# A graph transformer layer: context products per group inside the turns, gains and biases applied at the eviction

**Trace summary.** How to read it: one execution, slowest core, us unless ns; L and a number is a source line. 1 busy time by engine, 2 the same in 40 slices (tenths; PEclk the granted TensorE clock), 3 DMA queues, 4 the chain that set the end, 5 groups by cost and what they waited for, 6 DMA issues and landing times.

```text
span 2054.8 us, 23842 instructions
## 1 busy us (share of the span) xinstructions
PE 1724.0 (84%) x7224; PEld 1307.5 (64%) x7224; DVE 1124.7 (55%) x3113; ACT 557.9 (27%) x1311; POOL 967.2 (47%) x977
## 2 busy tenths in 40 slices
PE   0377879999887999997788999996879999777877
PEld 0255667777675777776666777775757777633356
DVE  7798443545432366675444666656355554556532
ACT  0023313333241332321212323231321122054502
POOL 2587777777777414444314333335054444323212
PEclk9988879999987999999979999998899999889969
DMA  4010000000100101123102111113021112400001
GB/s 160 7 56 2 12 2 2 2 2 3 46 22 2 39 16 60 59 62 117 61 23 62 55 47 51 48 54 128 1 72 55 57 57 68 60 1 0 0 5 58
DMA packets 47417, 84.04 MB, mean 41 GB/s; under 512 B 20662, under 2 KB 31050, under 8 KB 46218
## 3 DMA queue, kind: packets, MB, share of 16 engines
q0 software_dynamic: 32656, 56.25, 9.9%
q1 hardware_dynamic: 14650, 26.42, 3.7%
HBM read 74.54 MB, written 8.07 MB: 40 GB/s over the span
## 4 chain that ended last, share of the span: by engine, by line
PE 67%; DVE 19%; issue 6%; ACT 5%; DVEq 1%; POOL 1%; DMA 0%; SPq 0%; ACTq 0%; POOLq 0%
PE P L889 16%; PE P L875 16%; PE P L901 7%; PE P L719 6%; PE P L755 4%; PE P L823 4%; DVE AGG L1394 3%; PE P L693 3%; PE P L1050 2%; DVE ST L1208 2%; ACT UT L1161 2%; DVE XH L1236 2%; ACT QS L1124 1%; PE P L815 1%; PE P L948 1%
## 5 line engine op out<-in xcount | busy, mean ns | idle before, releaser
L622 POOL DMA_INDIRECT MSG<-support_rows,REC x416 | 407.7, 980 | 671.4 <-PE P L901 563.6
L606 POOL DMA_INDIRECT edge_records<-REC x392 | 393.0, 1003 | 124.2 <-issue 123.3
L875 PE MATMUL P<-big,W 128*128 128x250 f32 (+1 forms) x1280 | 353.8, 433 | 0.1
L889 PE MATMUL P<-W,UT 128*125 128x256 f32 x1600 | 353.3, 380 | 0.7 <-DVE X L1252 0.6
L889 PEld LDWEIGHTS P<-W,UT 128*125 128x125 f32 x1600 | 300.6, 188 | 48.2 <-issue 3.3
L875 PEld LDWEIGHTS P<-big,W 128*128 128x128 f32 x1280 | 236.4, 192 | 103.8 <-issue 5.8
L1394 DVE TENSOR_TENSOR AGG<-P,AGG 125x256 f32 x416 | 176.1, 423 | 210.9 <-PE P L901 117.6
L901 PE MATMUL P<-MSG,HOT 128*125 128x256 f32 x832 | 210.9, 399 | 49.6 <-DVE AGG L1394 44.3
L1138 ACT ACTIVATE UT<-P,B 128x375 f32<-128x375 f32 (+1 forms) x320 | 166.8, 521 | 302.8 <-PE P L875 302.7
L901 PEld LDWEIGHTS P<-MSG,HOT 128*125 128x125 f32 x832 | 162.1, 197 | 87.7 <-issue 51.8
L1252 DVE TENSOR_TENSOR X<-P,X 125x512 f32<-125x512 f32 (+1 forms) x120 | 71.0, 600 | 178.9 <-PE P L889 142.3
(11 more groups left out here) (224 smaller groups left out, 2141.8 us busy)
## 6 DMA issues: line engine op xcount, KB each, us to landing
W<-in_w SPq DMA_DIRECT2D x8, 1024.0 KB
MSG<-support_rows,REC POOLq DMA_INDIRECT x416, 2.8
edge_records<-REC POOLq DMA_INDIRECT x392, 2.1
AGG<-in_x SPq DMA_DIRECT2D x1, 3125.0 KB
support_rows<-QZ SPq DMA_DIRECT2D x5, 625.0 KB
out<-X SPq DMA_DIRECT2D x5, 625.0 KB
WVO<-in_w_vo SPq DMA_DIRECT2D x4, 512.0 KB
WQK<-in_w_qk SPq DMA_DIRECT2D x4, 512.0 KB, 3.7
```

Source lines behind the costliest of these rows:

```text
L606: pool.indirect_dma_start(rec_d, bass.IndirectOffsetOnAxis(ap=REC0[:, e, 3:4].bitcast(I32), axis=0), REC0[:, e, :], None).then_inc(sent[i] ...
L622: pool.indirect_dma_start(MSG[:, n % UNIT, :], None, sup_d, bass.IndirectOffsetOnAxis(ap=REC3[:, n, 0:1].bitcast(I32), axis=0)).then_inc(s ...
L875: mm = pe.matmul(WIDE[j % 2][:, 0:tiles * T], W1[:, k, j * 128:(j + 1) * 128], KX[:, k, span(g * GW + off * T, tiles * T)], start=(k == 0) ...
L889: mm = pe.matmul(pair_bank(f"down{h}", n)[0:T, i * D:(i + 1) * D], UT[h][:, j, at], W2[:, j, :], start=(j == 0), stop=(j == FB - 1))
```

**Old kernel.**

| | before |
|---|---|
| median time, us | 2049.51 |
| the profiled execution's time, us | 2056.74 |
| its span, us | 2054.8 |
| TensorE (PE) busy | 1724.0 us, 84% |
| VectorE (DVE) busy | 1124.7 us, 55% |
| ScalarE (ACT) busy | 557.9 us, 27% |
| GpSimd (POOL) busy | 967.2 us, 47% |
| mean granted TensorE clock | 0.921 |

**Reference program.**

```python
xn = _layernorm(x, axis=-1)
x = x + _L0_gnn_ref(xn, W, src, dst, edge_weight) + _L0_mix_ref(xn[None], ...)[0]
x = x + _L0_ffn_ref(_layernorm(x, axis=-1)[None], ...)[0]

def _linear_attn(x, Wq, Wk, Wv, Wo, bo):
    q = softmax(split(x @ Wq) * scale, axis=-1)
    k = softmax(split(x @ Wk) * scale, axis=-2)      # over all nodes
    v = split(x @ Wv)
    context = einsum('bhnd,bhne->bhde', k, v)
    out = einsum('bhnd,bhde->bhne', q, context)
    return out.transpose(0, 2, 1, 3).reshape(b, n, dm) @ Wo + bo

for i in range(DEPTH):                               # DEPTH = 4
    h = _layernorm(x, ln1_g[i], ln1_b[i])
    x = x + _linear_attn(h, Wq[i], Wk[i], Wv[i], Wo[i], bo[i])
    h = _layernorm(x, ln2_g[i], ln2_b[i])
    x = x + (gelu(h @ W1[i] + b1[i]) @ W2[i] + b2[i])
```

**Change tried.**

- The norm's gain and bias are applied by ScalarE when it evicts the transposed rows (`affine`), one instruction for each half of the features. `prep_qk`, `prep_biases`, `prep_m` and `spread_b` are gone, and so is the copy `fetch_q`.
- The softmax of the keys is kept as a running one: `kmax` follows each group's keys, each group's context product goes to a PSUM bank and is added to GN in SBUF by VectorE, with the sum so far scaled by exp of the change of the maximum.
- `context` of group g-1 stands in the turn, after the last down product and `norm_c` of group g+1; that of the last group stands between the layers. `turn_q` moves from the end of the turn to the place before `attend`. The product has the keys as the stationary side now, and GN is transposed in `fold`.
- In the front one norm of the input serves the graph convolution and the first layer (`calc_0`, `norm_0`), and keys, queries, support, softmax and context follow one another group by group.
- The query softmax reads the maximum and subtracts it straight from PSUM.
- The edges are spread over the turns in other numbers. Loops over groups on the chip are unrolled, and the finish reads S without a copy on GpSimd.

```diff
-HEAD_E = [0, 0, 4, 4]
-TURN_E = [[0] * NG, [0, 0, 8, 8, 8], [6] * NG, [6] * NG]
-TAIL_E = [0, 6, 6, 0]
+HEAD_E = [0, 0, 6, 6]
+TURN_E = [[0] * NG, [0, 0, 0, 8, 8], [8, 8, 8, 8, 8], [8, 6, 6, 6, 2]]
+TAIL_E = [0, 4, 4, 0]
...
         if back:
+            stage["kmax"](g - 1)
             stage["soften"]()
-        if front:
-            stage["fetch_q"](g + 1)
-        edges(1)
+        edges(sets >= 4)
         stage["down"](g, 0)
-        edges(1)
-        if front:
-            stage["attend"](g + 1)
-            edges(8)
-            stage["calc_c"](g + 1)
-        elif sets:
-            edges(8)
-        stage["down"](g, 1)
-        edges(1)
+        edges(sets >= 5)
         if back:
             stage["turn_q"](g - 1)
         if front:
-            stage["norm_c"](g + 1)
+            stage["attend"](g + 1)
+            edges(sets >= 8)
+            stage["calc_c"](g + 1)
+        else:
+            edges(sets >= 8)
+        stage["down"](g, 1)
+        edges(sets >= 6)
+        if front:
+            stage["norm_c"](l, g + 1)
+        if back:
+            stage["context"](l + 1, g - 1)
...
-    def layer(l, more):
-        sets = TURN_E[l]
-        for g in range(0, NG - 1):
-            stage["context"](g)
-
-        stage["soften"]()
-        stage["prep_biases"](l)
-        stage["turn_q"](NG - 1)
-        stage["context"](NG - 1)
-        stage["prep_m"]()
-        if more:
-            stage["spread_b"](l + 1)
-        stage["fold"]()
-        stage["fetch_q"](0)
-        if more:
-            stage["prep_qk"](l + 1)
...
+    for g in range(NG):
+        stage["keys"](g)
+        stage["queries"](g)
+        stage["kmax"](g)
+        stage["support"](g)
+        if g + 1 < NG:
+            stage["norm_0"](g + 1)
+        stage["soften"]()
+        if g + 2 < NG:
+            stage["calc_0"](g + 2)
+        stage["turn_q"](g)
+        stage["context"](0, g)
...
             stage["keys"](NG - 1)
+            stage["kmax"](NG - 1)
             stage["queries"](NG - 1)
+            stage["context"](l + 1, NG - 1)
+            edges(TAIL_E[l] >= 4)
+            stage["soften"]()
+            stage["turn_q"](NG - 1)
...
+            # TensorE
+            def context(l, g, xh):
+                keys_ = KK[g % 2]
+                def turn(i):
+                    turn_free(i)
+                    bank = turn_bank(c, i)
                     for k in range(KC):
+                        mm = pe.transpose(bank[0:T, k * 128:(k + 1) * 128], keys_[:, k, i * T:(i + 1) * T], ident[:, :])
+                    mm.then_inc(sem["t_ready"], 1)
+                def add(m, i):
+                    pe.wait_ge(sem["t_done"], c("t_done") + i + 1)
+                    return pe.matmul(pair_bank(c, 0)[:, m * D:(m + 1) * D], KT[:, i, m * 128:(m + 1) * 128], xh[:, i, :],
+                                     start=(i == 0), stop=(i == G - 1))
+                pe.wait_ge(sem["kexp"], c("kexp") + 1)
+                turn(0)
+                turn(1)
+                pair_free(0)
+                for i in range(G):
+                    add(0, i)
+                    if i + 2 < G:
+                        turn(i + 2)
+                for i in range(G):
+                    mm = add(1, i)
+                mm.then_inc(sem["row_ready"], 1)
...
+            # ScalarE
+            def affine(out_, bank, l, first, tiles, gain, bias):
+                for k in range(KC):
+                    ins = act.activation(out_[:, k, first * T:(first + tiles) * T], bank[:, k, :], ACT.Identity,
+                                         bias=column(l, bias, k), scale=column(l, gain, k))
+                ins.then_inc(sem["t_done"], 1)
...
+            def context(l, g):
+                p = g % 2
                 act.wait_ge(sem["kmax_ready"], c("kmax_ready"))
+                if g:
+                    act.activation(AL[:, p, :], DM[:, p, :], ACT.Exp)
                 for k in range(KC):
+                    ins = act.activation(KK[p][:, k, :], KK[p][:, k, :], ACT.Exp, bias=NM[:, p, k:k + 1], scale=QSCALE,
+                                         accum_out=KS[:, p, k:k + 1])
+                ins.then_inc(sem["kexp"], 1)
+                wait(act, sem["row_ready"], c("row_ready"))
                 for i in range(G):
+                    act.wait_ge(sem["t_ready"], c("t_ready") + i + 1)
+                    act.activation(KT[:, i, :], turn_bank(c, i)[0:T, 0:D], ACT.Copy).then_inc(sem["t_done"], 1)
...
+            # VectorE
+            def kmax(g):
+                p = g % 2
+                dve.wait_ge(sem["wide_done"], c("wide_done"))
+                step(dve.tensor_reduce(MX[:, :], KK[p], axis=AX_X, op=ALU.max))
+                if g == 0:
+                    dve.tensor_scalar(NM[:, p, :], MX[:, :], -QSCALE, None, ALU.mult).then_inc(sem["kmax_ready"], 1)
+                else:
+                    step(dve.scalar_tensor_tensor(NM[:, p, :], MX[:, :], -QSCALE, NM[:, 1 - p, :], ALU.mult, ALU.min))
+                    dve.tensor_tensor(DM[:, p, :], NM[:, p, :], NM[:, 1 - p, :], ALU.subtract).then_inc(sem["kmax_ready"], 1)
```

More of the change, by code:

```diff
@@ L1 @@
-from contextlib import ExitStack, contextmanager
+from contextlib import ExitStack
 import concourse.bass as bass
@@ L52 @@
 COUNTS = {
[L53 to L69, removed]
+    "calc_a": {"xa_ready": G},
+    "calc_c": {"xc_ready": G},
+    "norm_a": {"t_ready": NP, "t_done": NP},
+    "norm_c": {"t_ready": NP, "t_done": NP},
+    "support": {"row_ready": NP, "sup_done": NP, "sup_stored": 16},
+    "keys": {"wide_ready": 2 * KC, "wide_done": 2 * KC},
+    "kmax": {"kmax_ready": 1},
+    "queries": {"row_ready": NP, "row_done": NP, "qz_ready": 1},
+    "soften": {"qe_ready": 1, "qn_ready": 1},
+    "turn_q": {"t_ready": NP, "t_done": NP},
+    "context": {"kexp": 1, "t_ready": G, "t_done": G, "row_ready": 1, "row_done": 1},
+    "fold": {"gn_ready": 1, "gt_ready": 1, "gs_ready": 1, "cm_ready": 1, "cm_done": 1, "m_ready": 1, "ms_done": 1},
     "attend": {"row_ready": NP, "row_done": NP},
@@ L106, in over @@
             for sem, n in COUNTS[stage].items():
[L107 to L132, removed]
+                self.at[sem] += n
 def wait(eng, sem, value):
-    if not isinstance(value, int) or value > 1:
+    if value > 0:
         eng.wait_ge(sem, value)
@@ L168, in layers, with edges, turn @@
-def layers(eng, c, stage):
+    return {**idle, "up": lambda l, g, part: c.over(f"up{part}"), "down": lambda g, h: c.over(f"down{h}"),
+            "edges": lambda p: c.over(f"edges{p}"), "sorted": lambda: None, "calc_0": lambda g: c.over("calc_a"),
+            "norm_0": lambda g: c.over("norm_a")}
+def layers(stage):
     half = [0]
-    def add_edges(sets):
-        if sets:
+    def edges(needed=True):
+        if needed:
             stage["edges"](half[0])
             half[0] = 1 - half[0]
-    def turn(g, front, back, sets):
-        def edges(least):
-            add_edges(sets >= least)
+    def turn(l, g, sets):
+        front, back = g < NG - 1, g > 0 and l < LAYERS - 1
@@ L237, in layer @@
         stage["attend"](0)
-        add_edges(HEAD_E[l] >= 4)
+        edges(HEAD_E[l] >= 3)
         stage["calc_c"](0)
-        add_edges(HEAD_E[l] >= 2)
-        stage["norm_c"](0)
+        edges(HEAD_E[l] >= 4)
+        edges(HEAD_E[l] >= 5)
+        edges(HEAD_E[l] >= 6)
+        stage["norm_c"](l, 0)
         for g in range(NG):
-            if l == 1 and g == 2:
+            if l == 1 and g == FIRST_EDGES:
                 stage["edges_first"]()
-            turn(g, g < NG - 1, g > 0 and more, sets[g])
+            turn(l, g, TURN_E[l][g])
@@ L272, in layers @@
[L272 to L277, removed]
-        stage["soften"]()
[L279 to L285, removed]
-    stage["keys"](NG - 1)
-    stage["kmax"]()
-    stage["turn_q"](NG - 2)
-    stage["queries"](NG - 1)
-    stage["open"]()
@@ L292, in layers @@
-    for l in range(LAYERS):
-        layer(l, l < LAYERS - 1)
+            stage["context"](l + 1, NG - 1)
+            edges(TAIL_E[l] >= 4)
+            stage["soften"]()
+            stage["turn_q"](NG - 1)
+FIRST_EDGES = 3
+assert sum(HEAD_E + TAIL_E + sum(TURN_E, [])) * HU == NCH, sum(HEAD_E + TAIL_E + sum(TURN_E, [])) - NCH // HU
 def gps_layer(nc, x, src, dst, ew, w_gnn, w_qk, w_vo, w_1, w_2, cols, b_o, b_2, w_fx, w_xt, w_slice,
@@ new lines, in load_vo, with load_1, load_2 @@
+            def load_vo(l):
+                wait(sp, sem["m_ready"], c("m_ready"))
+                sp.dma_start(WVO[:, :, :], w_vo[l]).then_inc(sem["w_vo"], 16)
+                sp.dma_start(BO[:, :], b_o[l:l + 1, :]).then_inc(sem["w_vo"], 16)
+                c.over("load_vo")
+            def load_1(l):
+                wait(sp, sem["wide_ready"], c("wide_ready"))
+                sp.dma_start(W1[:, :, :], w_1[l]).then_inc(sem["w_1"], 16)
+                c.over("load_1")
+            def load_2(l):
+                wait(sp, sem["row_done"], c("row_done"))
+                sp.dma_start(W2[:, :, :], w_2[l]).then_inc(sem["w_2"], 16)
```

(216 more changed lines are left out.)

658 lines of the change are left out of this document (266 added, 392 removed).

**After the run.** New time over old: 1.0207, so slower.

The changed kernel takes 2092.34 us (median of 4 runs, 2088.66 to 2093.75) against 2049.64 us before (four runs by then): a ratio of 1.0207, 95% interval 1.0189 to 1.0226. It is 42.7 us slower. The profiled execution after has a span of 2091.8 us, 37.0 us above the profiled one of before.

What follows compares the result with a forecast made beforehand. TensorE in program order was taken to bound the kernel; three passages netting 15 to 30 us, an even front and a few us from unrolled slices and the finish summed to about 27 us less: 2022 us, range 1965 to 2066.

Steps and rivals of the forecast that it cites:

- TensorE in program order bounds the kernel: Turns of layer 0 and passage to layer 1: TensorE busy 233.59 of 240 us and 86.89 of 110 us.
- The passage between two layers: From last residual add to next up product, about 100 us after layer 0: expected to shrink by 35 to 40 us.
- The terms named for it: Passage: four contexts at 6.8 us, folding 5.50 and 2.07 us, other work about 14 us removed; about 8 us added.
- the price of a context in a turn: Each turn taking on a context: 5.7 us plus a wait of about 2 us; four turns give back 31 us.
- net gain per passage: Passage saving less what the turns give back: 5 to 10 us, over three passages 15 to 30 us.
- the front even: Front: saving one of two input norms and its transposes was taken to offset serialised softmax, transposes and context per group.
- The prediction's case for the other side: Front chain stalls TensorE 8 us in five groups, turn waits double to 4 us: about 2070 us; slower, chance 0.28.
- The rest of the kernel, behind the last layer: Unrolled slices and the finish without copies: a few us of gain.

**Why the prediction was wrong.**

The forecast was 2022 us, 27 us faster, in a range of 1965 to 2066; measured were 2092.34 us, 42.7 us slower.

The main cause of the loss: two pieces of ready work stand on ScalarE behind work that isn't ready, and TensorE, which bounds the kernel, stands with them. In the nine turns that hold a context product the exponentials of the keys are queued behind the second norm's evictions; moving only those exponentials ahead took the kernel from 2092.3 to 2058.2 us. In the front the evictions of the query transposes are queued behind the write of X, the residual rows, for a later group; moving only that write took it to 2063.7 us. With both moved it takes 2028.4 us, 0.9898 of the kernel before.

Point by point:

- That TensorE in program order bounds the kernel was right: what the two moves give back are its waits in the turns and the front with the lower clock behind them, and the two gains add up (34.1 and 28.6 us alone, 63.9 us together).
- The passage between two layers (from the last residual add to the next up product) was to shrink by 35 to 40 us, 105 to 120 us over three. They shrank by 31.3, 28.8 and 22.7 us, 82.8 together. The terms named for it (27.3 us of products and about 14 us of other work gone, about 8 us added) give 33 us, or 41 if the 7.6 us of products for the biases are not among the 14. They were sized for four contexts out of five, but the contexts of two groups stay in the passage: that of the last group, and that of the group before it, which follows the last down product of the layer. Why the second and third passage shrank less isn't shown.
- **The step that failed first** was the price of a context in a turn, put at 5.7 us plus a wait of about 2 us, 31 us for four. A turn of layer 0 with one grew from 53.4 to 64.7 us, 11.3 us, and the turns of all layers together by 119.7 us where 93 (three times 31) had been forecast. The wait and its reason, the exponentials behind the second norm's evictions on ScalarE, were seen and nearly right in size, 2.77 us. What was missed is that TensorE runs slower behind it (mean granted clock 0.64 over the next 4.7 us), and that 5.7 us are the products alone: the transposes of the keys come on top, 42.5 us over 20 groups in the kernel before, 2.1 us each. Even with the exponentials early, the context with its transposes and waits takes 7.02 us of a turn, not 5.7. So the net gain per passage, put at 5 to 10 us, was a loss of 5.9 us for layer 0. With both ScalarE moves that layer and its passage take 343.8 us against 348.4 before, a gain of 4.6 us; but over all layers the turns then take 1.7 us more than the passages give, so the forecast gain of 15 to 30 us isn't there even without the waits.
- **The second step that failed** was to call the front even. It takes 16.4 us more. The prediction's case for the other side had a stall of 8 us in each of five groups, from the chain of queries, softmax, transposes and exponentials. Such a stall is there (in the second group 6.5 us for the softmax and 2.2 us for the exponentials), but it stays when the write of X is moved, and the front then ends at 296.5 us, 12.7 us ahead of the kernel before. What tips the front is that write, which has no reader there: 8.4 to 11.1 us in each of three groups. What pays for the stall that is left (the one norm less, or something else) was not tested.
- The rest of the kernel, behind the last layer, was put at a few us of gain; it is 16.3 us shorter. Which of its parts gave that (unrolled loops, two banks for the transposes, no copies on GpSimd) was not tested.
- The order of ScalarE's queue was read for the turns, and its wait priced; in the front it was not, so the write of X was missed. The case for the other side, about 2070 us, had waits in the turns doubled to 4 us and the stall of the front's chain; the waits were 2.8 us, and the write of X was not in it.

What stays open: layers 1 and 2 hold edge sets in other numbers (54 before and 56 after in the two together), so their +17.3 and +64.2 us can't be divided exactly into contexts and edges. The products of the edges still wait 59.5 us for VectorE's sums with both moves (44.3 us in the kernel before); what that costs was not tested.

**What to carry to other kernels.**

When work moves into a stretch without slack, write down the order of every queue that it passes, and not only the time it takes: here ScalarE was 28% busy, and its order alone cost 64 us. Work that is ready early goes early into its engine's queue (the exponentials right behind the maximum), and a write that nobody nearby reads goes behind whatever the bounding engine waits for. In the profile such a fault reads as a wait of TensorE on an engine that idled just before it.

**What the runs showed of the hardware.**

At the end of turn 3 of layer 0 (counted from 0), TensorE stood 0.8 us in the norm's transposes and then 2.8 us for the exponentials. The granted clock was 1.00 up to the end of that wait, 0.64 over the next 4.7 us, and 1.00 again after that. With the exponentials moved ahead, the wait in the same place was 0.49 us, and the clock stayed at 1.00. So a wait cost more than its length here: in that turn 2.28 us less of it gave back 3.85 us. In the front of the changed kernel, with waits of 6.5 and 8.4 us, a stretch of 10.4 us had a granted clock of 0.50 throughout:

```profile
162.00:172.40 10.40, 1.93 (x9) 1.57 (x9) 6.60 (x33) 3.18 (x7) 7.97 (x9) 0.50 0.03 2
172.40:184.20 11.80, 9.45 (x33) 7.55 (x34) 0.32 (x2) 4.28 (x12) 9.06 (x10) 0.64 0.04 3
184.20:193.20 9.00, 8.60 (x36) 6.22 (x34) 3.59 (x7) 1.72 (x4) 6.87 (x8) 1.00 0.03 2
```

The Trainium skill, page "TensorE: Matmul & The Clock Gate", section "What's actually happening", has the clock at either 1.2 or 2.4 GHz and nothing between; the rows agree, with 0.50 and 1.00 in whole stretches, and 0.64 read as a mean over both.
